# Self-attention scores as float32 products over 64 rows, both heads side by side, with a new order of the engines' work

## What was changed

The high and low parts and their stacking go. q and k of both heads lie in one float32 buffer, head 0 in rows 0 to 63 and head 1 in rows 64 to 127; GpSimd adds the two rotary terms straight into it, in four moves of 32 rows. One call makes the scores of a block row for both heads, with products over 64 rows and exact widths. For the block rows 4 to 7 each head uses both its banks. Four units of exponentials are held; the transposed ones of the first half have a buffer of their own. The body of a pair is written out step by step on each engine. The transposes are copied by ScalarE, except four chunks a pair. The projections all go through one bank. Before the first pair, x is loaded, normalised and transposed in halves, 30 products on constant data run first on TensorE, and the first projections have banks of their own; x of the second sequence is normalised and transposed in the last pair but one of the first.

```diff
-PROBS = 3
+PROBS = 4
+PARTS = (0, 2, 1, 3)
+WARM = 30
 LAG = 2
...
+T_ORDER = ((0, 0), (0, 1), (1, 0), (1, 1), (3, 0), (2, 0), (2, 1), (3, 1), ("sums", 0), (4, 1), (4, 0), (5, 1), (5, 0),
+           (6, 0), (7, 0), (6, 1), (7, 1), ("sums", 1))
+ON_DVE = ((1, 0, 0), (1, 1, 0), (5, 1, 4), (6, 0, 4))
...
-        stk = sb_in(m1, "stk", [P, 2, 2, 3, SEQ], F32R)
-        qk_hi = sb_in(m1, "qk_hi", [P, 2, SEQ], F32R)
-        qk_lo = sb_in(m1, "qk_lo", [P, 2, SEQ], F32R)
...
+        qk = sb_in(m1, "qk", [P, 2, 2, SEQ])
...
+        pt0 = sb_in(m1, "pt0", [P, 2, 4, HALF])
...
+        def score_bank(k, hh, c):
+            return 2 * hh + (k % 2 if k < 4 else c // HALF)
+        def scores_of(k, hh):
+            if k < 4:
+                return sc[:, score_bank(k, hh, 0), 0:(k + 1) * P]
+            return sc[:, 2 * hh:2 * hh + 2, :].rearrange("p a b -> p (a b)")[:, 0:(k + 1) * P]
...
-            def stack(PT, u):
-                for which in range(2):
-                    sp.wait_ge(s_lo, PT * 4 + 2 * (which + 1))
-                    for hh in range(2):
-                        for part in range(2):
-                            rows = slice(64 * part + 32 * hh, 64 * part + 32 * hh + 32)
-                            for buf, hl in ((qk_hi, 0), (qk_lo, 1)):
-                                src = buf[rows, which, :].bitcast(F32)
-                                if which == 0:
-                                    at = 64 * hl + 32 * part
-                                    sp.dma_start(stk[at:at + 32, u, hh, 0, :].bitcast(F32), src).then_inc(s_stk[u], 16)
-                                else:
-                                    for dup in range(2):
-                                        at = 64 * dup + 32 * part
-                                        sp.dma_start(stk[at:at + 32, u, hh, 1 + hl, :].bitcast(F32), src).then_inc(s_stk[u], 16)
...
-            def rotate(PT):
-                for j in range(4):
-                    pool.wait_ge(s_rope, PT * 4 + j + 1)
-                    if j >= 2:
-                        pool.wait_ge(s_hi, PT * 4 + j - 1)
-                    pool.tensor_tensor(rot[:, j % 2], t1[:, j % 2], t2[:, j % 2], ALU.add).then_inc(s_rot, 1)
-                    pool.wait_ge(s_rot, PT * 4 + j + 1)
-                    pool.wait_ge(s_hi, PT * 4 + j + 1)
-                    dst = slice(HALF * (j % 2), HALF * (j % 2 + 1))
-                    pool.tensor_tensor(qk_lo[:, j // 2, dst], rot[:, j % 2], qk_hi[:, j // 2, dst].bitcast(F32),
-                                       ALU.subtract).then_inc(s_lo, 1)
-            for u in range(2):
-                scale_wq(u, u, 0)
-            rotate(0)
+            def rotate(PT, j, u, so_far):
+                pool.wait_ge(s_rope, PT * 4 + j + 1)
+                for move, (hh, part) in enumerate(((0, 0), (0, 1), (1, 0), (1, 1))):
+                    rows, at, cols = moved_rows(hh, part, j)
+                    if so_far is not None or move:
+                        pool.wait_ge(s_rot, move if so_far is None else so_far + move)
+                    pool.tensor_tensor(qk[at:at + 32, u, PARTS[j] // 2, cols], t1[rows, j % 2], t2[rows, j % 2], ALU.add).then_inc(s_rot, 1)
...
-            def scores(PB, u, n):
-                _, qi, hh = unit(n)
-                if n >= 2:
-                    pe.wait_ge(s_exp, PB * UNITS + n - 1)
-                q = stk[:, u, hh, 0, qi * P:(qi + 1) * P]
-                for c, w in score_chunks(qi):
-                    out = sc[:, 2 * (n % 2) + c // HALF, 0:w]
-                    diag = c <= qi * P < c + HALF
-                    pe.matmul(out, q, stk[:, u, hh, 1, c:c + w], start=True, stop=False)
-                    last = pe.matmul(out, q, stk[:, u, hh, 2, c:c + w], start=False, stop=not diag)
+            def proj(PT, u, j, seq):
+                if j == 0:
+                    pe.wait_ge(s_wq, PT + 1)
+                    pe.wait_ge(s_v, PT * 2)
+                elif j < 5:
+                    pe.wait_ge(s_rope, PT * 4 + j)
+                else:
+                    pe.wait_ge(s_v, PT * 2 + 1)
+                proj_into(pj[:], u, j, seq)
+            def scores(PB, u, k, behind=True):
+                if k in (0, 4):
+                    if isinstance(PB, int) and PB == 0 and k == 0:
+                        pe.wait_ge(s_rot, MOVES)
+                    else:
+                        pe.wait_ge(s_rot, PB * (4 * MOVES) - 2 * MOVES + MOVES * (2 if k == 0 else 4))
+                    pe.wait_ge(s_first, 1 if k == 0 else 2)
+                if k == 0 and behind:
+                    pe.wait_ge(s_exp, PB * UNITS)
+                elif k >= 2:
+                    pe.wait_ge(s_exp, PB * UNITS + 2 * (k - (2 if k < 4 else 1)) + 2)
+                for c in range(0, (k + 1) * P, HALF):
+                    w = min(HALF, (k + 1) * P - c)
+                    diag = c <= k * P < c + HALF
+                    for hh in range(2):
+                        rows = slice(64 * hh, 64 * (hh + 1))
+                        last = pe.matmul(sc[:, score_bank(k, hh, c), 0:w], qk[rows, u, 0, k * P:(k + 1) * P], qk[rows, u, 1, c:c + w],
+                                         start=True, stop=not diag)
                     if diag:
-                        o = qi * P - c
-                        last = pe.matmul(sc[:, 2 * (n % 2) + c // HALF, o:o + P], ident_b[:], causal_b[:],
-                                         start=False, stop=True)
+                        for hh in range(2):
+                            last = pe.matmul(sc[:, score_bank(k, hh, c), w - P:w], ident_b[:], causal_b[:], start=False, stop=True)
                 last.then_inc(s_s, 1)
...
+            def values(PB, u, g, kts):
+                for eng, count in needed(range(4 * g, 4 * g + 4), kts.stop).items():
+                    pe.wait_ge(s_ev[eng], PB * EVACS[eng] + count + EVAC_BASE)
+                if kts.start == 0:
+                    pe.wait_ge(s_v, (PB + 1) * 2)
+                if g:
+                    pe.wait_ge(s_ot, PB * 2 + 1)
                 tiles = 4 * (g + 1)
-                for kt in range(tiles):
+                for kt in kts:
                     q0 = max(0, kt - 4 * g) * P
                     for hh in range(2):
                         last = pe.matmul(ob[DH * hh:DH * (hh + 1), q0:HALF], v[:, u, kt, DH * hh:DH * (hh + 1)],
-                                         pt[:, hh, kt, q0:HALF], start=kt == 0, stop=kt == tiles - 1)
-                last.then_inc(s_pv, 1)
+                                         (pt if g else pt0)[:, hh, kt, q0:HALF], start=kt == 0, stop=kt == tiles - 1)
+                if kts.stop == tiles:
+                    last.then_inc(s_pv, 1)
...
+            pe.wait_ge(s_warm, 1)
+            for _ in range(WARM):
+                pe.matmul(ob[:], warm[:, 0:P], warm[:, 0:HALF], start=True, stop=True)
+            pe.wait_ge(s_ident, 16)
+            for h in range(2):
+                pe.wait_ge(s_xn, h + 1)
+                for c in (h, 2 + h):
+                    x_transposes(0, c, sc[:, c, :])
+                if h == 0:
+                    pe.wait_ge(s_wq, 1)
+                    pe.wait_ge(s_xtv, 1)
+                    pe.wait_ge(s_xta, 1)
+                    proj_into(first_bank[0], 0, 0, 0)
+            proj_into(first_bank[1], 0, 1, 0)
+            pe.wait_ge(s_xtv, 2)
+            pe.wait_ge(s_xta, 2)
+            for j in (2, 3):
+                proj_into(first_bank[j], 0, j, 0)
+            for j in (4, 5):
+                pe.wait_ge(s_rope, j - 3)
+                proj_into(first_bank[j - 4], 0, j, 0)
+            pe.wait_ge(s_identb, 16 * 2)
...
+                    seq = b + 1 if first else b
+                    turn = nxt2 and isinstance(pair, int) and not first and b < BATCH - 1
+                    scores(PB, u, 2)
+                    transposes(PB, 0, 0)
+                    transposes(PB, 0, 1)
+                    scores(PB, u, 3)
+                    transposes(PB, 1, 0)
+                    transposes(PB, 1, 1)
+                    if nxt:
+                        proj(PB + 1, 1 - u, 0, seq)
+                    transposes(PB, 3, 0)
+                    transposes(PB, 2, 0)
+                    scores(PB, u, 4)
+                    transposes(PB, 2, 1)
+                    if nxt:
+                        proj(PB + 1, 1 - u, 1, seq)
+                    transposes(PB, 3, 1)
+                    inverse_T(PB, 0)
+                    scores(PB, u, 5)
+                    values(PB, u, 0, range(4))
+                    transposes(PB, 4, 1)
+                    if nxt:
+                        proj(PB + 1, 1 - u, 2, seq)
+                    transposes(PB, 4, 0)
+                    scores(PB, u, 6)
+                    transposes(PB, 5, 1)
+                    if nxt:
+                        proj(PB + 1, 1 - u, 3, seq)
+                    transposes(PB, 5, 0)
+                    scores(PB, u, 7)
+                    transposes(PB, 6, 0)
+                    if turn:
```

(188 more changed lines are left out.)

313 lines of the change are left out of this document (130 added, 183 removed).

## The program it belongs to

```python
qkv = x @ W_qkv                                  # 16 heads of 64, x already layer-normed
q, k, v = (to_heads(t) for t in jnp.split(qkv, 3, axis=-1))
q, k = (apply_rope(q), apply_rope(k))            # t * cos + rotate_half(t) * sin
dots = jnp.einsum('bhid,bhjd->bhij', q, k) * HEAD_DIM ** (-0.5)
dots = jnp.where(causal, neg, dots)              # 1024 x 1024 for each of 2 x 16 heads
attn = jax.nn.softmax(dots, axis=-1)
out = jnp.einsum('bhij,bhjd->bhid', attn, v)
out = jax.nn.relu(out.transpose(0, 2, 1, 3).reshape(b, n, INNER) @ W_o1) @ W_o2
```

## Baseline

| | us |
|---|---|
| median of 3 runs | 1297.23 (1295.38 to 1305.17) |
| the profiled execution | 1304.04 |
| its span | 1301.9 |
| TensorE busy, products | 1052.6 (81%) |
| VectorE busy | 757.5 (58%) |
| ScalarE busy | 594.6 (46%) |
| GpSimd busy | 382.0 (29%) |

### One profiled run, no edit

The page is one execution under the profiler, slowest core; times in us unless marked ns, Lnnn a source line. Parts: engine busy times, 40 slices in busy tenths (PEclk is TensorE's granted clock), DMA queues, the critical chain, the costliest instruction groups (busy, mean ns, idle before and its releaser), DMA issues.

```text
span 1301.9 us, 20760 instructions
## 1 busy us (share of the span) xinstructions
PE 1052.6 (81%) x6178; PEld 708.4 (54%) x6178; DVE 757.5 (58%) x1697; ACT 594.6 (46%) x1308; POOL 382.0 (29%) x350
## 2 busy tenths in 40 slices
PE   3688998899878979889989988977797834998940
PEld 1465566556645446655665565543554623887840
DVE  4266656664754265666476655356467862766638
ACT  1164446544644134654564455155645412665620
POOL 2133213311302021331133110000103575777760
PEclk9699999999989989999999999988898956999975
DMA  3552355235512235523552262006001294665527
GB/s 125 153 144 66 94 126 142 64 86 134 134 42 66 65 93 127 143 65 86 134 142 58 75 162 88 1 10 284 1 1 39 78 360 129 180 191 173 150 67 280
DMA packets 79347, 148.30 MB, mean 114 GB/s; under 512 B 15835, under 2 KB 57641, under 8 KB 78640
## 3 DMA queue, kind: packets, MB, share of 16 engines
q1 hardware_dynamic: 67760, 128.27, 35.1%
q0 software_dynamic: 9216, 17.08, 3.7%
q10 hardware_dynamic: 2304, 2.10, 0.5%
HBM read 75.80 MB, written 45.88 MB: 93 GB/s over the span
## 4 chain that ended last, share of the span: by engine, by line
PE 47%; DVE 22%; issue 14%; ACT 7%; POOL 5%; DMA 4%; SPq 1%; ACTq 0%; DVEq 0%; POOLq 0%
PE bank L630 10%; DVE nmax L1302 7%; PE bank L608 5%; PE scores L726 4%; PE bank L571 4%; PE scores L589 3%; DMA yg<-ysb,dest 3%; ACT pt L1014 3%; DVE x L1720 2%; POOL xs L524 2%; PE scores L590 2%; DVE t L1295 2%; PE scores L988 2%; PE bank L577 2%; POOL yg L546 2%
## 5 line engine op out<-in xcount | busy, mean ns | idle before, releaser
L1010 ACT ACTIVATE probs<-scores,nmax 128x128 f32<-128x128 f32 (+7 forms) x256 | 188.9, 739 | 263.7 <-DVE nmax L1302 261.8
L1302 DVE TENSOR_REDUCE nmax<-scores 128x1 f32<-128x128 f32 (+7 forms) x256 | 191.8, 754 | 45.7 <-PE scores L593 38.5
L485 POOL TENSOR_TENSOR rot<-t 128x512 f32<-128x512 f32 x64 | 81.1, 1267 | 443.3 <-DVE t L1295 443.3
L608 PE MATMUL bank<-ident,probs 128*128 128x128 f32 x1152 | 173.4, 277 | 38.1 <-ACT pt L1014 38.0
L589 PE MATMUL scores<-stk 128*128 128x512 f32 (+2 forms) x384 | 163.0, 424 | 49.5 <-ACT probs L1010 34.1
L351 DVE COPY pt<-bank 128x128 f32<-128x128 f32 (+1 forms) x192 | 93.3, 486 | 129.6 <-PE bank L608 129.6
L608 PEld LDWEIGHTS bank<-ident,probs 128*128 128x128 f32 x1152 | 127.2, 141 | 72.6 <-ACT pt L1014 32.5
L546 POOL DMA_INDIRECT yg<-ysb,dest x128 | 126.1, 985 | 48.8 <-issue 26.0
L630 PE MATMUL bank<-pt,v 128*64 128x512 f32 (+3 forms) x768 | 132.5, 494 | 0.0
L590 PE MATMUL scores<-stk 128*128 128x512 f32 (+2 forms) x384 | 131.1, 349 | 0.0
L1014 ACT ACTIVATE pt<-bank 128x512 f32<-128x512 f32 (+1 forms) x192 | 103.3, 538 | 56.4 <-PE bank L608 56.4
(11 more groups left out here) (242 smaller groups left out, 1744.3 us busy)
## 6 DMA issues: line engine op xcount, KB each, us to landing
stk<-qk_hi SPq DMA_DIRECT2D x192, 128.0 KB, 2.3
stk<-qk_lo SPq DMA_DIRECT2D x192, 128.0 KB, 2.3
xs<-in_blank SPq DMA_DIRECT2D x16, 1056.0 KB, 6.0
x<-xs SPq DMA_DIRECT2D x128, 132.0 KB
vals<-yg SPq DMA_DIRECT2D x16, 512.0 KB, 10.6
wbuf<-in_wqkv SPq DMA_DIRECT2D x16, 384.0 KB, 5.5
t<-in_x SPq DMA_DIRECT2D x2, 1024.0 KB, 7.0
xb<-in_x SPq DMA_DIRECT2D x2, 1024.0 KB, 7.4
```

The source lines that it names most:

```text
L608: last = pe.transpose(tb[idx % 2][:, P * i:P * (i + 1)], probs[:, n % PROBS, (c + i) * P:(c + i + 1) * P], ident[:])
L1010: act.activation(probs[:, n % PROBS, 0:w], src, ACT.Exp, bias=nmax[:, n:n + 1], accum_out=rs[:, n:n + 1]).then_inc(s_exp, 1)
L1302: dve.tensor_reduce(nmax[:, n:n + 1], src, axis=AX, op=ALU.max, negate=True).then_inc(s_mx, 1)
```

## Timing with the edit

The kernel now needs 4.8% less time.

The changed kernel takes 1237.02 us in the median of four runs (1236.62 to 1239.61), against 1296.31 us for the kernel before in four runs: a ratio of 0.952 (95% interval 0.949 to 0.956), 59 us less. The profiled execution took 1239.6 us with a span of 1237.8 us, 64.1 us less than the span before (the profiled execution of before was among the slower ones of its kernel, so the spans differ by more than the medians).

A forecast was written before the change was run, and what follows sets the result against it. It took the attention part to be bound by waits in the order of work, with TensorE busiest but not full (174.0 of 200 us); 64 us from pairs plus some 10 elsewhere: 1297 - 74 = 1223 us, range 1165 to 1310.

The forecast's parts named there:

- The products themselves hardly get cheaper: Attention scores on TensorE: the new float32 products cost 1 to 2 us a pair of heads more than the old ones.
- the gain must come from the order: Attention pairs: transposes, projections and the next pair's first scores fill TensorE's waits, some 5.5 us idle a pair.
- 40 us a pair instead of 44: Attention part: the time of each pair of heads falls from 44 to 40 us.
- 64 us less: Attention part, all 16 pairs of heads: total gain from going to 40 us a pair instead of 44.
- The prologue by halves, and the batch change moved into an earlier pair, give some 10 us: Ahead of the first pair and at the change to the second sequence: some 10 us gained from both together.
- What is removed lies off TensorE: Score preparation: high parts on ScalarE (0.63 us each), low parts on GpSimd and 24 DMA copies a pair don't load TensorE.
- The row halves don't overlap, 1350 us: Rival, attention scores: some 7 us a pair more, half hidden in idle time, 1350 us; slower by over 1% had chance 0.16.

## Afterwards

### Why the prediction was right

The kernel before was not bound by its products in the attention part, although TensorE was busy for 39.7 of the 43.8 us of a pair of heads, and the changed kernel nearly is. The main cause of the outcome, for some 42 of the 64 us between the two profiled executions (all pairs behind the first), is that the new order fills TensorE's idle time (4.1 to 0.95 us a pair), with products that take nearly the same busy time (39.7 and 39.2 us). Two runs show from both sides that the order and not the products bounded these pairs. With the second score product of each head left out of the kernel before, it took 1299.9 us, no less than with it (ratio 0.999, 0.997 to 1.002): lighter products brought nothing in its old order, where TensorE's idle time in a pair grew from 4.1 to 5.8 us instead. With the two heads' products issued one after the other in the changed kernel, TensorE had 10.1 us more to do in a pair, and the pair took 10.07 us more: there each microsecond of a product counts. Whether the old products, high and low, would gain as much in a new order, no run tested. Another 24 us come from the first pair and what stands ahead of it, told below.

"The products themselves hardly get cheaper", "the gain must come from the order": right. The prediction priced both kinds of scores from the traces, and put the new ones at 1 to 2 us a pair above the old. That size was off, to the cautious side: all that TensorE does in a pair got 0.6 us shorter. It took the eight recorded passes of two overlapping heads, a block row of 1024 columns (512 columns of a float32 product leave two passes in the profile), for 2.1 us. With the heads apart, the four passes of one head at 1024 columns took 1.91 us, and in the changed kernel the eight passes of both heads took 1.92 us: the second head is free. This agrees with the Trainium skill, which says in "TensorEngine Tiling (Array Packing)", Key Properties, that tiles of the array work independently and can run products in parallel.

"40 us a pair instead of 44": right, 40.1 against 43.8 us, and in part by luck. The prediction took TensorE's idle time for 5.5 us a pair, from a stretch of 200 us that also holds the thinner work of the batch change; in the pair itself it was 4.1 us. Too much idle time to fill and too much for the products nearly cancelled each other.

"64 us less": too much. Only the ordinary pairs gain 3.7 us, twelve of them. The pair that now holds the batch change takes 60.5 us, where the one that held it before took 59.1 us. The last pair takes 39.4 us where it took 35.5: TensorE stood for 8.0 us of it, against 6.5 before, and its mean granted clock was 0.91, against 1.00. There is no next pair whose projections could fill it, which is the likely reason. Over all pairs behind the first, 42 us are gained.

"The prologue by halves, and the batch change moved into an earlier pair, give some 10 us": the other term that was mis-sized, together with the 64 us. The first pair's second value product starts at 71.45 instead of 95.50 us, 24 us earlier, and the batch change gives nothing. Most of the 24 us isn't the halving but the stacking: with high and low parts, 24 copies by DMA stood between the first rotary terms and the first scores, the last 16 issued 0.64 us apart, and the last 2.4 us under way. With those copies put back into the changed kernel and the first pair waiting for them, the first pair's last output came 16.3 us later (93.76 against 77.44 us). The other 8 us belong to what else changed in the prologue together (halves, more banks, products on constant data ahead), which no run took apart. The chain of waits of the kernel before shows the row of copies from 42.38 us on, but the rows that the prediction read begin at 200 us, and it had put the stacking down as lying off TensorE. So the sum came out close (1223 against 1237 us) since two errors partly met: 22 us too much for the pairs (64 against 42), and 14 too little for the prologue and batch change (10 against 24). Of the 14 us that were still missing, these two account for 8; most of the rest is the difference between the profiled executions (64 us) and the medians (59 us).

"What is removed lies off TensorE" is true of its load and not of its place. With 24 copies, four ScalarE copies and four GpSimd subtractions a pair put back as idle work, the steady pairs took 40.46 instead of 40.10 us, and the kernel 1256.4 us, still 0.967 of the kernel before. With the copies alone put back, and every pair's scores made to wait for them, each pair waited 10.2 us and the kernel took 1412.1 us. In the new order the last rotary terms are done 1.4 us before the next pair's first scores, which leaves no room for 16 copies 0.64 us apart. So projections this late can't be had with those copies of whole rows in between; copies by halves of the columns were not tried. And work put back at the wrong place in a queue costs more than its load: the same four ScalarE copies, placed one or two steps earlier in ScalarE's queue, stood up to 3 us each waiting for GpSimd and took the pair to 44.0 us and the kernel to 1306.6 us.

That the order fills the waits was shown on the changed kernel too, and more strongly than foreseen. With the same products, buffers and prologue, but an order in the manner of before (scores, projection, transposes of the row before, copies in turn on two engines), a pair took 58.0 us and the kernel 1507.8 us, 16% more than the kernel before. TensorE stood for 12.4 us of the pair, 6.6 of them for ScalarE's copies of the transposes and 4.0 for one copy on VectorE, and its products took 6.4 us longer at a mean clock of 0.91. So the scores of two heads at once, and the added buffers, are no gain by themselves. How much of it is the order and how much the split of the copies between ScalarE and VectorE stays open, since both were undone together.

"The row halves don't overlap, 1350 us": the rival was rightly named and too small. With the two heads one after the other the kernel took 1411.9 us. The rival had put 7 us a pair more on TensorE than before, and half of it in idle time; measured, TensorE had 9.5 us more to do than before (49.3 against 39.7 us), of which filled idle time hid 3.2 us and 6.35 us made the pair longer.

### What to carry to other kernels

A TensorE that is busy for 90% of a stretch may still not be what bounds it: leave a product out and see whether the time moves, and look at the granted clock too. If the time doesn't move, work on the order of the queues first; then the products' cost begins to count. Before a copy or conversion is written off as off the path, ask what must wait for its end, once in the prologue and once in the steady loop, since the place of a transfer can be worth far more than its load: here 10.2 us a pair where it was waited for, and 0.36 us, with more work beside it, where it wasn't. Products over half of the rows should be issued with the two halves alternating, here into banks of their own; whether a shared bank would do was not tried.

### What was not expected of the hardware

Where bad order left TensorE idle, the granted clock fell behind it and made the wait dearer. In the changed kernel with a plain order, whose pair is 21% idle, these two stretches follow each other (start and end, length, then busy us and instructions of TensorE, its weight loads, VectorE, ScalarE and GpSimd, the granted clock, the DMA share and GB/s):

```profile
246.00:250.50 4.50, 2.31 (x18) 1.74 (x16) 1.53 (x3) 3.40 (x7) 4.12 (x4) 0.91 0.00 0
250.50:254.00 3.50, 3.50 (x13) 1.47 (x12) 0.42 (x1) 0.27 (x1) 0.39 (x1) 0.62 0.00 0
```

TensorE was busy for half of the first, and in the second the clock is for the most part at its lower level, 1.2 of 2.4 GHz. Over the pair the same products took 45.6 us at a mean clock of 0.91, and 39.2 us in a pair of the changed kernel at 1.00. The kernel before shows the same with its second score product left out: after 5.5 us in which TensorE was busy for 3.4, the clock had a mean of 0.62 for 4.5 us, and a value product took 4.0 us instead of 2.3. Part of what a lighter load saves is lost that way.

VectorE and GpSimd slow each other. The copy that spreads the inverse sums over 512 columns was 427 ns long in the kernel before and is 760 ns in the mean in the kernel after (groups by line and form, first before, then after, from 200 to 376 us: busy us, mean ns, idle us before):

```profile
L1308 DVE COPY rinv<-rsi 128x512 f32<-128x512 f32 x8 | 3.4, 427 | 0.3
```

```profile
L1401 DVE COPY rinv<-rsi 128x512 f32<-128x512 f32 x8 | 6.1, 760 | 0.3
```

The mean hides two kinds. In the kernel after, the copy at 206.23 us, in the middle of GpSimd's moves of 204.63 to 215.34 us, took 1.28 us; the one at 227.35 us, as GpSimd's moves end, took 0.55 us, and those at 716.02 and 736.95 us, with GpSimd idle, 0.43 us. It goes the other way too: in the kernel before, the copy at 161.68 us kept its 0.43 us, and GpSimd's subtraction that began at 161.78 us took 1.45 us instead of 1.28. The Trainium skill, "GPSIMD Engine Reference", Specifications, says that GpSimd's interfaces to SBUF are shared with VectorE, which fits.

GpSimd is busy for 21 of 40 us a pair after the change and for 11 of 44 before. A move of 32 rows takes 1.27 us, as long as a sum over 128 rows did (1.27 us), and a pair now has 16 such moves where it had four sums and four subtractions.
